# Attention with its 32 heads written out, and the first head's rows loaded during the projections

### What is the reference?

```python
# xn = layernorm(x); 16 heads of 16, 2 batches: 32 heads in all
Q = (xn @ WQ + bQ).reshape(b, n, 16, 16)
K = (xn @ WK + bK).reshape(b, n, 16, 16)
V = (xn @ WV + bV).reshape(b, n, 16, 16)
Qr = einsum('bnhd,dr->bnhr', Q, WQr)          # 16 x 16
Kr = einsum('bnhd,dr->bnhr', K, WKr)
scores = einsum('bnhr,bmhr->bnhm', Qr, Kr) / 4
out = einsum('bnhm,bmhv->bnhv', softmax(scores), V).reshape(b, n, d)
x = x + out @ WO + bO
```

### What was edited?

Four things change together. All heads are written out, with no loop. Head 0's four row tiles are allocated outside the stages and loaded within the first stage, at its groups 6 and 7, once groups 0 to 3 (all of batch 0) are stored; TensorE starts head 0's row scores without waiting for GpSimd's constants. x is loaded in pieces of 4, 8, 8 and 12 tiles instead of four of 8, the later ones only once the two bias columns have landed, and ScalarE issues the bias columns ahead of the rank blocks, WV and bV, with a semaphore of its own for bV. VectorE copies the turned weights between the moments and the normalisation of group 0.

```diff
--- before.py
+++ after.py
@@ -175,7 +175,15 @@
 
 
 
-def phase_qkv(nc, io, x_sb, v_sb, ident, q_dram, k_dram):
+def load_head_rows(eng, dram, tiles, landed, row, side, first):
+
+    for r, part in enumerate((Q_PARTS, K_PARTS)[side]):
+        if (r < MAX_PARTS) == first:
+            for to, at in zip(tiles, (DK * r, (DK * r + MAX_ROWS) % P)):
+                eng.dma_start(to[at:at + DK, :], dram[part, bass.ds(row, DK), :]).then_inc(landed, 16)
+
+
+def phase_qkv(nc, io, x_sb, v_sb, ident, q_dram, k_dram, head0, head0_in):
     with ExitStack() as ctx:
         m = Mem(nc, ctx, "qkv")
         w_sb = {s: m.sb(f"w{s}", [P, DC, D]) for s in "qkv"}
@@ -200,6 +208,7 @@
 
         w_in = {s: m.sem(f"w_in{s}") for s in "qkv"}
         b_in = m.sem("b_in")
+        bv_in = m.sem("bv_in")
         x_in = [m.sem(f"x_in{n}") for n in range(4)]
         consts = m.sem("consts")
         blocks = m.sem("blocks")
@@ -236,13 +245,22 @@
         @block.sync
         def _(sp):
             xs = io["x"].rearrange("b (t p) d -> p (b t) d", p=P)
-            for n in range(4):
-                sp.dma_start(x_sb[:, 8 * n:8 * n + 8, :], xs[:, 8 * n:8 * n + 8, :]).then_inc(x_in[n], 16)
+            for n, (t, to) in enumerate(((0, GT), (GT, 3 * GT), (3 * GT, 5 * GT), (5 * GT, TILES))):
+                sp.dma_start(x_sb[:, t:to, :], xs[:, t:to, :]).then_inc(x_in[n], 16)
                 if n == 0:
                     sp.wait_ge(consts, 5)
                     rank_blocks(sp, "k")
 
+                    sp.wait_ge(b_in, 32)
+
             def group(n, s, turn, ahead):
+                if isinstance(n, int) and n >= LAST:
+                    side = n - LAST
+                    if n == LAST:
+                        for q in range(2):
+                            sp.wait_ge(stored[q], 16 * 4 * QC // 2)
+                    for first in (True, False):
+                        load_head_rows(sp, (q_dram, k_dram)[side], head0[2 * side:2 * side + 2], head0_in, 0, side, first)
                 b, col = v(n) // QC, (v(n) % QC) * GROUP
                 for j in range(4):
 
@@ -280,15 +298,18 @@
 
         @block.scalar
         def _(act):
-            for s in "qkv":
+            def load_weights(s):
                 act.dma_start(w_sb[s][:, :, :], weights[s].rearrange("(c p) n -> p c n", p=P)).then_inc(w_in[s], 16)
-                if s == "k":
-                    act.wait_ge(consts, 5)
-                    rank_blocks(act, "q")
+
+            load_weights("q")
+            load_weights("k")
             with nc.allow_non_contiguous_dma(reason="two bias columns"):
                 for s in "qk":
                     act.dma_start(bcol[s][:, :], biases[s].rearrange("(c p) -> p c", p=P)).then_inc(b_in, 16)
-            act.dma_start(bv[:, :], row_bcast(io["bV"], D)).then_inc(b_in, 16)
+            act.wait_ge(consts, 5)
+            rank_blocks(act, "q")
+            load_weights("v")
+            act.dma_start(bv[:, :], row_bcast(io["bV"], D)).then_inc(bv_in, 16)
 
             def copy_xnT(n, s):
                 act.wait_ge(turned, v(n + 1))
@@ -320,27 +341,34 @@
 
             dve.wait_ge(consts, 3)
 
-            def fold():
+            def copy_turned():
                 for n, s in enumerate("qk"):
                     dve.wait_ge(wt_done, n + 1)
                     dve.tensor_copy(wT[s][:, :, :], (pT, pV)[n][:, :, 0:D]).then_inc(wt_out, 1)
+
+            def copy_folded():
                 for n, s in enumerate("qk"):
                     dve.wait_ge(wf_done, n + 1)
                     dve.tensor_copy(wf[s][:, :, :], pQK[:, DC * n:DC * (n + 1), 0:D]).then_inc(wf_out, 1)
                 dve.wait_ge(wf_done, 3)
                 dve.tensor_copy(bf[:, :, :], pV[:, 0, 0:2 * DC].rearrange("p (n c) -> p n c", n=2)).then_inc(wf_out, 1)
 
-            def norm(n):
+            def moments(n):
                 own = Chain(dve, dve_own, n * OWN_LN)
                 rows = [tile_of(x_sb, v(n * GT) + j) for j in range(GT)]
                 if early(n, 1):
                     dve.wait_ge(x_in[0], 16)
+                elif isinstance(n, int) and n == 1:
+                    dve.wait_ge(x_in[1], 16)
                 elif isinstance(n, int) and n == 2:
 
-                    for c in range(1, 4):
+                    for c in range(2, 4):
                         dve.wait_ge(x_in[c], 16)
                 layer_norm_stats(dve, own, rows, stats, mom, var_ready)
                 assert own.n == OWN_LN
+
+            def norm(n):
+                rows = [tile_of(x_sb, v(n * GT) + j) for j in range(GT)]
                 dve.wait_ge(rstd_ready, v(n + 1))
                 if not early(n, 1):
 
@@ -351,6 +379,7 @@
 
             def group(n, s, turn, ahead):
                 if ahead:
+                    moments(n + 1)
                     norm(n + 1)
                 for j in range(4):
                     dve.wait_ge(part0_ready, v(n * 4 + (j + 1)))
@@ -373,9 +402,11 @@
                                       .to_broadcast([P, HEADS, 2, DK]), ALU.add).then_inc(v_out, 1)
 
             OWN_LN = 10
+            moments(0)
+            copy_turned()
             norm(0)
-            fold()
-            dve.wait_ge(b_in, 48)
+            copy_folded()
+            dve.wait_ge(bv_in, 16)
             turns(dve, group, GROUPS, 2, FIRST, LAST)
             dve.wait_ge(v_out, 2 * GROUPS)
 
@@ -390,7 +421,7 @@
                                          w_sb[s][:, c, c2 * P:(c2 + 1) * P], ident[:, :])
                 t.then_inc(wt_done, 1)
             pe.wait_ge(blocks, 16 * 2 * (P // DK))
-            pe.wait_ge(b_in, 48)
+            pe.wait_ge(b_in, 32)
             for n, s in enumerate("qk"):
                 pe.wait_ge(wt_out, n + 1)
                 for c in range(DC):
@@ -456,7 +487,7 @@
     return rows[b * HEADS:(b + 1) * HEADS, :].rearrange("h (q n) -> (h q) n", n=INV)
 
 
-def phase_attention(nc, io, x_sb, v_sb, num_dram, den_dram, inv_dram, q_dram, k_dram, sums, table):
+def phase_attention(nc, io, x_sb, v_sb, num_dram, den_dram, inv_dram, q_dram, k_dram, sums, table, head0, head0_in):
     SLOTS = 3
     NH = BATCH * HEADS
     STEPS = QC * KT
@@ -471,14 +502,13 @@
     SIDE = STEPS - HALF - 2
     LEFT_OUT = (16, 32, 44)
     PLACES = STEPS + 1 + len(LEFT_OUT)
-    FIRST, LAST = 1, NH - 4
-    assert (LAST - FIRST) % SLOTS == 0 and STEPS % SLOTS == 1 and PLACES % RING == 0
+    assert STEPS % SLOTS == 1 and PLACES % RING == 0
     with ExitStack() as ctx:
         m = Mem(nc, ctx, "att")
-        qs = [m.sb(f"qs{s}", [ROWS, SEQ], BF16) for s in range(SLOTS)]
-        ks = [m.sb(f"ks{s}", [ROWS, SEQ], BF16) for s in range(SLOTS)]
-        q2 = [m.sb(f"q2{s}", [P, SEQ], BF16) for s in range(SLOTS)]
-        k2 = [m.sb(f"k2{s}", [P, SEQ], BF16) for s in range(SLOTS)]
+        qs = [head0[0]] + [m.sb(f"qs{s}", [ROWS, SEQ], BF16) for s in range(1, SLOTS)]
+        q2 = [head0[1]] + [m.sb(f"q2{s}", [P, SEQ], BF16) for s in range(1, SLOTS)]
+        ks = [head0[2]] + [m.sb(f"ks{s}", [ROWS, SEQ], BF16) for s in range(1, SLOTS)]
+        k2 = [head0[3]] + [m.sb(f"k2{s}", [P, SEQ], BF16) for s in range(1, SLOTS)]
         vh = [m.sb(f"vh{s}", [P, KT, DK + 1]) for s in range(SLOTS)]
         probs = m.sb("probs", [P, 2 * HALF, GROUP])
         mx4 = [m.sb(f"mx4{s}", [P, KT, QC]) for s in range(SLOTS)]
@@ -498,7 +528,7 @@
         pS = m.ps("pS", [P, RING, BANK])
         pA = m.ps("pA", [P, BANK])
 
-        qk_in = [m.sem(f"qk_in{s}") for s in range(SLOTS)]
+        qk_in = [head0_in] + [m.sem(f"qk_in{s}") for s in range(1, SLOTS)]
         shift_in = [m.sem(f"shift_in{s}") for s in range(SLOTS)]
         consts = m.sem("consts")
         acc_clear = m.sem("acc_clear")
@@ -525,16 +555,8 @@
         inv_stored = m.sem("inv_stored")
         block = ctx.enter_context(nc.Block())
 
-        def heads(eng, head, first=FIRST, last=LAST):
-
-
-            for n in range(first):
-                head(n, n % SLOTS, n // SLOTS, NH - 1 - n)
-            with eng.Fori(0, (last - first) // SLOTS) as i:
-                at = Step(eng, i)
-                for n in range(first, first + SLOTS):
-                    head(SLOTS * at + n, n % SLOTS, at + n // SLOTS, SLOTS)
-            for n in range(last, NH):
+        def heads(eng, head):
+            for n in range(NH):
                 head(n, n % SLOTS, n // SLOTS, NH - 1 - n)
 
         def is_head(n, k):
@@ -555,14 +577,9 @@
 
         NT = bank(SIDE_PLACE)[0:SHIFT_ROWS * KT, 0:P]
 
-
         def load_rows(eng, n, s, side, first):
-            dram, tile, twin, sel = ((q_dram, qs[s], q2[s], Q_PARTS), (k_dram, ks[s], k2[s], K_PARTS))[side]
-            for r, part in enumerate(sel):
-                if (r < MAX_PARTS) == first:
-                    for to, at in ((tile, DK * r), (twin, (DK * r + MAX_ROWS) % P)):
-                        eng.dma_start(to[at:at + DK, :],
-                                      dram[part, bass.ds(v(n * DK), DK), :]).then_inc(qk_in[s], 16)
```

(21 more changed lines are left out.)

### What did one profiled run look like?

One profiled execution on the slowest core, in us unless ns is written; L12 is line 12 of the kernel. 1 busy time (PEld: TensorE's weight loads), 2 busy tenths in 40 slices (PEclk: granted clock), 3 DMA queues, 4 the chain that ended last, 5 costly groups with the idle time before them and its releaser, 6 DMA issues. The chain is left out here.

```text
span 3027.5 us, 55214 instructions
## 1 busy us (share of the span) xinstructions
PE 2451.5 (81%) x14814; PEld 1114.2 (37%) x14814; DVE 2322.7 (77%) x3787; ACT 1715.4 (57%) x3510; POOL 999.1 (33%) x755
## 2 busy tenths in 40 slices
PE   7698999999999999999956977736576677597772
PEld 4322333333333323332235566612122223456662
DVE  6698999999999999999537833328799998693334
ACT  3237787878878778888815322216466565532221
POOL 3500000000000000000201566663699996146662
PEclk9879999999999999999987999967799999699997
DMA  4505111111111111111244189871343442226997
GB/s 143 133 22 166 47 35 40 47 49 47 40 35 47 49 49 40 37 45 47 91 153 132 30 217 233 204 115 19 81 115 98 117 110 66 80 77 172 228 238 202
DMA packets 255284, 294.91 MB, mean 97 GB/s; under 512 B 39121, under 2 KB 210449, under 8 KB 254929
## 3 DMA queue, kind: packets, MB, share of 16 engines
q1 hardware_dynamic: 213280, 234.30, 26.3%
q0 software_dynamic: 33104, 46.42, 8.4%
q10 hardware_dynamic: 8544, 10.11, 1.2%
HBM read 223.35 MB, written 66.75 MB: 96 GB/s over the span
## 5 line engine op out<-in xcount | busy, mean ns | idle before, releaser
L732 DVE TENSOR_REDUCE att_mx<-att_pR 128x1 f32<-128x512 f32 x2048 | 1266.8, 682 | 74.2 <-PE att_pR L775 73.8
L713 ACT ACTIVATE att_probs<-att_pS 128x512 f32<-128x512 f32 x2048 | 1064.3, 603 | 260.1 <-PE att_pS L805 259.6
L805 PE MATMUL att_pS<-att_q,att_k 64*128 64x512 bf16 (+1 forms) x2048 | 704.7, 381 | 0.3 <-ACT att_probs L713 0.2
L822 PE MATMUL att_pA<-att_probs,att_vh 128*17 128x512 f32 x4096 | 544.7, 604 | 8.4 <-ACT att_acc_sb L694 8.1
L775 PE MATMUL att_pR<-att_ks,att_qs 64*128 64x512 bf16 x1024 | 402.3, 393 | 48.0 <-DMA att_k<-key_parts 27.2
L775 PE MATMUL att_pR<-att_k,att_q 64*128 64x512 bf16 x1024 | 402.4, 393 | 0.7 <-DVE att_mx L732 0.7
L805 PE MATMUL att_pS<-att_qs,att_ks 64*128 64x512 bf16 (+1 forms) x2048 | 399.2, 379 | 0.2
L2161 PE MATMUL sc_pY<-sc_hc,all_ident 128*128 128x512 f32 x512 | 264.6, 642 | 124.0 <-DVE sc_hc L2118 100.0
L775 PEld LDWEIGHTS att_pR<-att_ks,att_qs 64*128 64x128 bf16 x1024 | 95.4, 93 | 561.2 <-DVE att_mx L732 490.3
L2027 POOL TENSOR_TENSOR sc_bh<-ssm_du,sc_b 128x1024 f32<-128x1024 f32 x128 | 297.5, 2357 | 9.8 <-DVE sc_hc L2118 5.6
L657 POOL TENSOR_TENSOR att_neg<-att_mx,att_minus 128x16 f32<-128x16 f32 x32 | 7.1, 221 | 853.4 <-DVE att_mx L740 853.4
(11 more groups left out here) (297 smaller groups left out, 3586.9 us busy)
## 6 DMA issues: line engine op xcount, KB each, us to landing
sc_b<-scan_rows SPq DMA_DIRECT2D x128, 256.0 KB, 3.3
expert_sum<-att_zeros SPq DMA_DIRECT2D x4, 4224.0 KB, 21.6
att_qs<-query_parts SPq DMA_DIRECT2D x192, 64.0 KB, 2.1
att_q<-query_parts SPq DMA_DIRECT2D x192, 64.0 KB, 2.2
f1e_wgu<-in_w_gate SPq DMA_DIRECT2D x64, 192.0 KB, 4.1
f1e_wgu<-in_w_up SPq DMA_DIRECT2D x64, 192.0 KB, 4.1
f2e_wgu<-in_w_gate SPq DMA_DIRECT2D x64, 192.0 KB, 3.9
f2e_wgu<-in_w_up SPq DMA_DIRECT2D x64, 192.0 KB, 4.2
```

Of the source, the lines that this page charges most:

```text
L713: act.activation(probs[:, k % (2 * HALF), :], bank(place(k)), ACT.Exp, scale=float(DK) ** -0.5).then_inc(expd, 1)
L732: dve.tensor_reduce(mx4[s][:, k // QC, k % QC:k % QC + 1], pR[:, (s + k) % 3, :], AX.X, ALU.max).then_inc(maxed, 1)
L805: mm = pe.matmul(bank(place(k)), kk[rows, t * P:(t + 1) * P], q[rows, c * GROUP:(c + 1) * GROUP], start=not half, stop=bool(half))
L822: mm = pe.matmul(pA[32 * c:32 * c + DK + 1, :], vh[s][:, t, :], probs[:, (HALF * g + j) % (2 * HALF), :], start=(t == 0), stop=(t == KT - ...
```

### How long did it take before?

| | before |
|---|---|
| median of 3, us | 3036.11 |
| profiled execution, us (its span) | 3029.57 (3027.5) |
| PE busy in the span | 2451.5 us, 81% |
| DVE busy in the span | 2322.7 us, 77% |
| ACT busy in the span | 1715.4 us, 57% |
| mean granted TensorE clock | 0.914 |
| instruction queues q8, q14 | 143 packets of 2.34 MB, 213 packets of 1.74 MB in all |

### Faster or slower?

Run time went down by 1.7%.

The changed kernel takes 2985.87 us (median of 4, 2977.57 to 2987.59), against 3036.43 us before (median of 4, 3028.75 to 3039.89): ratio 0.9834, 95% interval 0.9811 to 0.9858, 50.6 us by the medians. The profiled execution has a span of 2983.0 us.

A forecast was written before the change was run, and what follows sets the result against it. The prediction took TensorE as busy almost all the time in the attention, only TensorE and VectorE setting a head's pace. Gains of 32 + 13.5 + 6 = 51.5 us, from a base between 3036 and 3030, gave 2981 us (2968 to 3004, 8 cases in 10).

The forecast's parts named there:

- A jump costs 4.0 us, 32 in all: Attention loop on TensorE: each of eight jumps back loses 4.0 us, wait plus pipeline refilling; writing heads out gains 32 us.
- TensorE's one wait for a head's key rows stays: Attention: the one 7.5 us wait for key rows, for a transfer queued behind clearing the expert sums, stays.
- Head 0's maxima start 13.5 us earlier: Behind the barrier: with rows loaded already and constants waited for later, maxima start just behind the 0.48 us memset, 13.5 us less.
- About 6 us at the fold, nothing or 1 us lost at the end of the stage: First stage: about 6 us of TensorE's 7.50 us fold wait for bV gained; extra load issues on SP cost nothing or 1 us.
- The base: Starting time from which the gains were subtracted: between the median and the profiled execution, 3036 and 3030 us.
- The way to a slower kernel, that straight code can't be fetched fast enough: All 32 heads: two 4 us fetch waits per head give about 3230 us, one 3105; slower by over 0.3%: chance 0.03.

### Why was the prediction right, and where a step was off?

**The cause.** The largest part of the 50.6 us, 29.9 us between head 0's mark and head 31's (the instruction that runs once a head's maxima are complete), comes from TensorE's own jump at the end of each turn of the loop over the heads. With all other engines written out and the loop put back on TensorE alone, the kernel took 3014.2 us, against 3013.2 with the loop on all engines and 2985.87 with none. With nine heads in the body of TensorE's loop, two jumps instead of eight, it took 2989.2, and 8.1 us more between the two marks than with no jump. In the trace of the kernel before each of the eight jumps has a wait of 2.30 to 2.97 us on TensorE that no semaphore explains (20.4 us in all), and the marks of the heads are 31.2 us further apart for them. The Trainium skill, "Runtime: NRT & Kernel Launch", section "Instruction fetch mechanics", says that a taken branch to code outside the two pages held forces a fetch by DMA before the engine can go on. The trace agrees: the wait is there at each jump back and at no other head, and TensorE's loop alone adds 29 packets to one instruction queue (114 to 143). That the engine waits for such a fetch isn't shown by it: at the first jump this queue moved a packet between 361 and 362 us and one between 364 and 365, but none from 362 to 364, where TensorE waited until 363.92, and two jumps over nine heads added 20 packets. The Trainium skill, "Advanced Engine Details and Errata", section "Control Flow Timing", gives about 108 ns for a compare-and-branch; the 2.3 to 3.6 us measured around the jump are over twenty times that, so the branch itself isn't what is paid. The rest of the gain lies ahead of the heads' marks: 13.8 us at head 0's maxima and 5.7 us at the end of the first stage.

**A jump costs 4.0 us, 32 in all: right size, wrong reason for a third of it.** I put what a jump costs above its wait (20.4 us of waits in eight, 2.55 each) down to the pipeline that refills. What the trace shows is the clock. Behind six of the eight waits TensorE's granted clock was 0.50 (1.2 GHz) for over 3 us, and matmuls of 0.38 us took 0.63; these jumps cost 4.34 us in the mean. Behind the other two, with waits of 2.31 and 2.47 us, it stayed at 1.00 (2.4 GHz), and they cost 2.50 and 2.67. Refilling is worth 0.2 us, then, and the clock 1.55 where it falls. The sum was 31.2, but only 29.9 arrived between the first and the last mark: a written-out head takes 40.56 us against 40.50 in the loop, which with a few longer ones makes 2.2 us, and the head that waits for key rows is 0.8 us shorter.

**TensorE's one wait for a head's key rows stays: right.** It was 7.5 us and is 6.2, in the same head, where the clearing of the expert sums, issued at 209.6 us, took up to 27.2 us to land.

**Head 0's maxima start 13.5 us earlier: right, 13.80.** That both halves of this were needed I had only read from the code, and the runs show it. With TensorE waiting for GpSimd's constants ahead of head 0's row scores again the first maximum came 13.33 us behind VectorE's memset (2994.7 us), and with the rows loaded behind the barrier again 14.4 us (2997.6 us), against 0.47. Before the change it was 14.3, so either half alone gains at most 1 us.

**About 6 us at the fold, nothing or 1 us lost at the end of the stage: right.** The groups start 6.84 us earlier (23.06 to 16.22). VectorE's memset behind the barrier is only 5.67 us earlier, since the last stores now queue behind SyncE's loads of head 0's keys; with those loads taken out the time from GpSimd's last product to the memset went from 5.88 back to 4.65 us. The 6.84 and 5.67 us are of one execution each: with the same code in the first stage the groups started at 16.22 to 18.25 us and the memset at 120.25 to 123.91. With the old order of the loads put back, the memset behind the barrier came 5.3 us later and the kernel took 2992.2 us.

**The base was the step that failed in the sum.** The terms were 51.5 us, measured 50.6 by the medians and 49.3 by the marks. I took them from about 3033, between the median of 3036 and the profiled 3030. With one execution more the median of before is 3036.4, and these 3.4 us above 3033 are most of the 4.9 us between 2981 and 2985.9.

**The way to a slower kernel, that straight code can't be fetched fast enough: not seen.** From 475 to 1280 us the written-out heads fetched 50 packets on the queue that TensorE's loop feeds, the looped ones 72, and no wait without a releaser is left on TensorE in the attention.

### What carries over to other kernels?

A loop's price on a saturated TensorE is read from two rows: the wait put down to "issue" at the jump, and the granted clock right behind it. Count the jumps of the engine that sets the pace alone; here the loop on the four others as well cost nothing that could be measured (3013.2 against 3014.2 us). Where an instruction waits for two things that end together, moving one of them gains nothing; check the second before you price the first. Take a forecast from the median of the runs, and judge the parts by marks in the trace close to the change, as stretches that nobody touched differed by up to 14 us from profile to profile.

### What did the runs show of the hardware that was unexpected?

An idle stretch of 2.3 to 3.0 us on a TensorE that was otherwise full was followed by half the clock in six cases of eight, for over 3 us, and by the full clock in two: a jump cost 4.3 or 2.6 us. The lengths of the waits don't part them: 2.30 us was followed by the fall, 2.31 and 2.47 weren't.

Two jumps over a body of nine heads cost 6.4 and 5.3 us, against 3.9 in the mean for a body of three. 3.60 and 3.40 us of them are the wait (2.30 to 2.97 for the body of three); the rest goes with the clock, which behind the first of the two was 0.50 from 587 to 593 us. Why the waits are longer stays open.

With head 0's rows loaded behind the barrier, in 64 KB pieces by two queues, the 16 DMA engines were full (share 1.07) at 137 GB/s, while the stores at the end of the first stage in the changed kernel reached 314 to 331 GB/s (share 1.07 and 1.03). A piece that in the median lands 2.1 to 2.2 us after its issue then took up to 8.6 us, so the time to land can't be taken from a quiet stretch.

In the head 0 stretch, where TensorE has only the row scores to do, its granted clock is 0.50 before and after the change (141 to 161 us before, 120 to 160 us in the changed kernel). This costs nothing that is seen there, as VectorE's maxima set the pace: VectorE is busy 38.8 of the 40 us, and 19.8 of the 20 before.
